# A quantised feed-forward block: the inner activations of twelve tiles turned by a DMA transpose instead of by TensorE

**Trace summary.** The page is one execution under the profiler, slowest core; times in us unless marked ns, Lnnn a source line. Parts: engine busy times, 40 slices in busy tenths (PEclk is TensorE's granted clock), DMA queues, the critical chain, the costliest instruction groups (busy, mean ns, idle before and its releaser), DMA issues.

```text
span 92.0 us, 1791 instructions
## 1 busy us (share of the span) xinstructions
PE 77.9 (85%) x578; PEld 38.5 (42%) x585; DVE 71.2 (77%) x160; ACT 70.6 (77%) x131; POOL 58.1 (63%) x55
## 2 busy tenths in 40 slices
PE   3998998665888899999999999999999779897820
PEld 1432820213343363635546362554636446442410
DVE  2079373639779879999998999999899999799840
ACT  6187067996999998998999899899989898833300
POOL 1000694497699896897989789798978983320000
PEclk9999999999999999999999999999999999999996
DMA  2999999999000003032030303203030320300372
GB/s 46 255 308 361 400 405 395 387 387 348 17 0 0 0 4 125 1 113 104 10 114 0 114 0 125 101 13 114 0 115 6 114 105 9 114 4 0 132 266 73
DMA packets 6490, 11.92 MB, mean 130 GB/s; under 512 B 752, under 2 KB 1264, under 8 KB 6480
## 3 DMA queue, kind: packets, MB, share of 16 engines
q1 hardware_dynamic: 6480, 11.79, 35.9%
HBM read 7.59 MB, written 4.19 MB: 128 GB/s over the span
## 4 chain that ended last, share of the span: by engine, by line
PE 53%; DVE 21%; ACT 9%; issue 7%; DMA 4%; POOL 2%; SPq 0%; DVEq 0%; POOLq 0%; ACTq 0%
PE bank L682 16%; PE bank L724 13%; PE bank L744 9%; PE bank L696 6%; DVE amax L578 5%; DMA mix<-mix_stack 4%; ACT xs L395 4%; PE bank L663 3%; PE bank L706 2%; ACT y L391 2%; DVE bank L492 2%; DVE mix L515 2%; DVE amax L487 2%; DVE glu L482 2%; PE bank L775 2%
## 5 line engine op out<-in xcount | busy, mean ns | idle before, releaser
L358 POOL TENSOR_TENSOR xs<-y,row_sb 128x1024 f32<-128x1024 bf16 (+1 forms) x16 | 33.9, 2122 | 2.5 <-ACT y L391 2.5
L724 PE MATMUL bank<-wd,qiT 128*128 128x512 bf16 x83 | 21.4, 388 | 2.5 <-ACT qiT L424 1.6
L395 ACT ACTIVATE xs<-xs,rscales 128x512 f32<-128x512 f32 x32 | 21.4, 723 | 1.6 <-DVE rscales L478 1.5
L682 PE MATMUL bank<-x_sb,blocks_all 32*32 32x512 f32 x128 | 18.3, 650 | 1.0 <-ACT y L391 0.6
L744 PE MATMUL bank<-wgu,qT 128*128 128x256 bf16 x128 | 17.2, 275 | 1.5 <-ACT qT L414 0.9
L578 DVE TENSOR_REDUCE amax<-xs 128x2 f32<-128x1024 f32 x15 | 18.2, 1213 | 0.3
L340 POOL TENSOR_TENSOR glu<-glu,row_sb 128x256 f32<-128x256 f32 x15 | 10.9, 728 | 9.1 <-ACT glu L419 7.7
L744 PEld LDWEIGHTS bank<-wgu,qT 128*128 128x128 bf16 x128 | 12.0, 96 | 8.5 <-ACT qT L441 2.1
L724 PEld LDWEIGHTS bank<-wd,qiT 128*128 128x128 bf16 x90 | 7.6, 96 | 18.2 <-ACT qiT L424 10.4
L441 ACT ACTIVATE qT<-bank 128x1024 bf16<-128x1024 f16 x14 | 14.2, 1016 | 0.4 <-PE bank L696 0.4
L696 PE MATMUL bank<-eyes,xs 128*128 128x128 f16 x128 | 10.8, 220 | 2.0 <-ACT xs L395 1.6
(11 more groups left out here) (66 smaller groups left out, 66.2 us busy)
## 6 DMA issues: line engine op xcount, KB each, us to landing
x_sb<-x SPq DMA_DIRECT2D x16, 256.0 KB, 9.0
out<-res SPq DMA_DIRECT2D x15, 256.0 KB, 2.1
wgu<-w_gate_up SPq DMA_DIRECT2D x2, 512.0 KB, 6.8
wd<-w_down SPq DMA_DIRECT2D x1, 512.0 KB, 4.9
row_sb<-rows SPq DMA_DIRECT2D x1, 512.0 KB, 6.8
mix<-mix_stack SPq DMA_DIRECT2D x1, 396.0 KB, 4.0
row_sb<-rows SPq DMA_DIRECT2D x1, 384.0 KB, 8.3
row_sb<-rows SPq DMA_DIRECT2D x1, 256.0 KB, 5.1
```

Source lines behind the costliest of these rows:

```text
L358: nc.gpsimd.tensor_tensor(xs[:, c % XS_BUFS, 0:halves], y[:, c % Y_BUFS, :].unsqueeze(1).broadcast_to((P, halves, H)), inv_gu[:, 0:halves] ...
L395: nc.scalar.activation(xs[:, c % XS_BUFS, half, :], xs[:, c % XS_BUFS, half, :], ACT.Copy, bias=ROUND_MAGIC, scale=gu_scale(rscales, c, ha ...
L682: last = nc.tensor.matmul(mix_ps[c % 2][quarter, :], blocks_all[quarter, c, :], x_sb[quarter, c, :], start=True, stop=True)
L724: last = nc.tensor.matmul(down_bank(c), qiT[:, c % 2, i, :], top_half(wd[:, n, i]), start=(n == 0 and i == 0), stop=(n == PARTS - 1 and i ...
```

**Old kernel.**

| what | value |
|---|---|
| median of 3 runs | 93.77 us (93.65 to 94.73) |
| the profiled execution: its own time, its span | 93.76 us, 92.0 us |
| busy: TensorE, VectorE, ScalarE, GpSimd | 77.9, 71.2, 70.6, 58.1 us |
| granted clock of TensorE over the span | 0.992 |
| the turn of rows in the chain of waits at 30.21, and eight steps later at 62.36 us | 4.02 us for a step |
| VectorE's gate products in the chain at 66.53, 70.45 and 74.37 us | 3.92 us for a step |
| ScalarE: the turned inter out of PSUM (L424, at 51.25 us) | 0.36 us |

**Task.**

```python
def _dynamic_quant(x, inv_smooth):
    xs = x.astype(jnp.float32) * inv_smooth
    scale = jnp.maximum(jnp.max(jnp.abs(xs), axis=-1, keepdims=True) / QMAX, 1e-08)
    q = jnp.clip(jnp.round(xs / scale), -QMAX, QMAX)
    return (q, scale)

x_flat = x.reshape(-1, H).astype(jnp.bfloat16)        # 2048 rows, H = 512, I = 256
qg, sg = _dynamic_quant(x_flat, inv_gate)
qu, su = _dynamic_quant(x_flat, inv_up)
gate_out = _quant_gemm(qg, sg, w_gate, s_wgate)       # (q @ w.T) * scale * w_scale
up_out = _quant_gemm(qu, su, w_up, s_wup)
inter = jax.nn.silu(gate_out) * up_out
inter = jnp.clip(inter, -SWIGLU_LIMIT, SWIGLU_LIMIT).astype(jnp.bfloat16)
qi, si = _dynamic_quant(inter, inv_inter)
out = _quant_gemm(qi, si, w_down, s_wdown)
```

**Patch.** For tiles 0 to 11 ScalarE writes the quantised inter as float16. The scales are in units of 2**-24, so that the integers are float16's smallest steps and the conversion rounds them. A DMA transpose, issued from SyncE's queue, turns the tile from `qi` into `qi_turned`, which down takes as it is. The turn on TensorE and the copy out of PSUM stay for tiles 12 to 15 alone. In TensorE's step down comes behind gate and up, its results alternate between two PSUM banks, and VectorE adds x one step later.

```diff
+UNIT = 2.0**-24
+ROUND_MAGIC = (1.5 * 2.0**23 + float(0x6600)) * UNIT
-           inter=4, xi=4, amax_i=5, scale_i=5, quant_i=5, turn_i=6, qiT=6, down=6, res=6)
+           inter=4, xi=4, amax_i=5, scale_i=5, quant_i=5, turn_i=5, down=6, res=7)
+    BY_TENSOR = LAST - 3
+    QI_BUFS, TURN_BUFS = 2, 3
+        qi = sb("qi", [P, QI_BUFS, I], FP16)
+        qi_turned = sb("qi_turned", [P, TURN_BUFS, IC, P], FP16)
         def down_bank(c):
+            if c < BY_TENSOR:
+                return bank[:, 6 + c % 2, :]
...
-            for c in range(T - 1):
-                wait_tile(sp, res_done, c)
-                sp.dma_start(out_tiles[c], res[:, c % RES_BUFS, :]).then_inc(out_stored[c % RES_BUFS], 16)
+            for s in range(LAG["turn_i"], T - 1 + LAG["res"]):
+                c = s - LAG["turn_i"]
+                if c < BY_TENSOR:
+                    wait_tile(sp, qi_done, c)
+                    wait_tile(sp, down_done, c - TURN_BUFS)
+                    sp.dma_start_transpose(qi_turned[:, c % TURN_BUFS], qi[:, c % QI_BUFS, :]).then_inc(inter_turned[c % TURN_BUFS], 16)
+                if has(s, "res"):
+                    c = s - LAG["res"]
+                    wait_tile(sp, res_done, c)
+                    sp.dma_start(out_tiles[c], res[:, c % RES_BUFS, :]).then_inc(out_stored[c % RES_BUFS], 16)
...
             def quantise_inter(c):
                 rscales_ready(act, c + SCALE_I_SLOT)
+                if c < BY_TENSOR:
+                    wait_turned(act, c - QI_BUFS)
+                    nc.scalar.activation(qi[:, c % QI_BUFS, :], xi[:, c % XI_BUFS, :], ACT.Copy,
+                                         scale=inter_scale(rscales, c)).then_inc(qi_done, 1)
...
-                if has(s, "qiT"):
-                    evict_qiT(s - LAG["qiT"])
...
             gate(LAST - 1)
+            add_x(BY_TENSOR - 1)
...
             def down(c, between=None):
-                wait_tile(pe, qiT_done, c)
+                if c < BY_TENSOR:
+                    wait_turned(pe, c)
+                    turned_c = qi_turned[:, c % TURN_BUFS]
+                else:
+                    pe.wait_ge(qiT_done, c - BY_TENSOR + 1)
+                    turned_c = qiT[:, c % 2]
...
-                if c < LAST - 2:
+                if c < BY_TENSOR:
+                    wait_tile(pe, res_done, c - 2)
+                elif c == BY_TENSOR:
                     wait_tile(pe, res_done, c - 1)
...
                     if has(s, "turn"):
                         turn_tile(s - LAG["turn"])
-                    if has(s, "turn_i"):
-                        turn_inter(s - LAG["turn_i"])
                     if has(s, "mix") and s > AHEAD:
                         mix_tile(s)
+                    if has(s, "gate_up"):
+                        gate_up(s - LAG["gate_up"], parts)
                     if has(s, "down"):
                         down(s - LAG["down"])
-                    if has(s, "gate_up"):
-                        gate_up(s - LAG["gate_up"], parts)
```

More of the change, by code:

```diff
@@ L22 @@
 HALF_OFFSET = 1536.0
-ROUND_MAGIC = 1.5 * 2.0**23 + float(0x6600)
+UNIT = 2.0**-24
+ROUND_MAGIC = (1.5 * 2.0**23 + float(0x6600)) * UNIT
 LAG = dict(mix=0, y=0, xs=1, amax=2, scale=2, quant=2, turn=3, qT=3, gate_up=3, gate=4, silu=4, siluw=4, up=4,
-           inter=4, xi=4, amax_i=5, scale_i=5, quant_i=5, turn_i=6, qiT=6, down=6, res=6)
+           inter=4, xi=4, amax_i=5, scale_i=5, quant_i=5, turn_i=5, down=6, res=7)
 SCALE_I_SLOT = LAG["scale_i"] - LAG["scale"]
@@ L214, in adaln_ffn_kernel @@
         qi_done = sem("qi_done")
+        inter_turned = [sem(f"inter_turned_{b}") for b in range(TURN_BUFS)]
         tri_done = sem("tri_done")
@@ L229, in wait_tile, with wait_turned @@
                 eng.wait_ge(s, c + 1)
+        def wait_turned(eng, c):
+            if c >= 0:
+                eng.wait_ge(inter_turned[c % TURN_BUFS], 16 * (c // TURN_BUFS + 1))
         def has(s, stage):
@@ L343, in smooth_inter @@
                 wait_tile(pool, inter_done, c)
-                wait_tile(pool, tri_done, c - XI_BUFS)
+                if c - XI_BUFS < BY_TENSOR:
+                    wait_tile(pool, qi_done, c - XI_BUFS)
                 nc.gpsimd.tensor_tensor(xi[:, c % XI_BUFS, :], inter[:, c % 2, :], inv_i, ALU.mult).then_inc(xi_done, 1)
@@ L414, in _ @@
             nc.scalar.activation(qT[:, 0, 0:HC].rearrange("p c n -> p (c n)"), turned(0, 0), ACT.Copy,
-                                 bias=-HALF_OFFSET).then_inc(qT_done, 1)
+                                 scale=UNIT, bias=-HALF_OFFSET * UNIT).then_inc(qT_done, 1)
             def silu(c):
@@ L421, in evict_qiT @@
             def evict_qiT(c):
-                wait_tile(act, tri_done, c)
-                wait_tile(act, down_done, c - 2)
+                act.wait_ge(tri_done, c - BY_TENSOR + 1)
+                if c - 2 >= BY_TENSOR:
+                    wait_tile(act, down_done, c - 2)
                 nc.scalar.activation(qiT[:, c % 2].rearrange("p c n -> p (c n)"), turned_inter(c), ACT.Copy,
-                                     bias=-HALF_OFFSET).then_inc(qiT_done, 1)
+                                     scale=UNIT, bias=-HALF_OFFSET * UNIT).then_inc(qiT_done, 1)
             def quantise_inter(c):
                 rscales_ready(act, c + SCALE_I_SLOT)
-                nc.scalar.activation(xi[:, c % XI_BUFS, :], xi[:, c % XI_BUFS, :], ACT.Copy, bias=ROUND_MAGIC,
-                                     scale=inter_scale(rscales, c)).then_inc(qi_done, 1)
+                if c < BY_TENSOR:
[3 more added lines that the diff above has]
+                else:
+                    nc.scalar.activation(xi[:, c % XI_BUFS, :], xi[:, c % XI_BUFS, :], ACT.Copy, bias=ROUND_MAGIC,
+                                         scale=inter_scale(rscales, c)).then_inc(qi_done, 1)
             for s in range(3, DRAIN):
@@ L475, in scale_slot @@
                 nc.vector.tensor_scalar(scales[:, slot, :, 0:2], amax[:, slot, :].unsqueeze(1).broadcast_to((P, 2, 3)),
-                                        1.0 / QMAX, SCALE_FLOOR, ALU.mult, ALU.max).then_inc(scale_done, 1)
+                                        1.0 / QMAX / UNIT, SCALE_FLOOR / UNIT, ALU.mult, ALU.max).then_inc(scale_done, 1)
                 dve.wait_ge(scale_done, slot + 1)
@@ L566, in _ @@
             wait_tile(dve, tr_done, 0)
-            nc.vector.tensor_scalar(qT[:, 0, HC:2 * HC].rearrange("p c n -> p (c n)"), turned(0, 1), -HALF_OFFSET, None,
-                                    ALU.add).then_inc(qT_up_done, 1)
+            nc.vector.tensor_scalar(qT[:, 0, HC:2 * HC].rearrange("p c n -> p (c n)"), turned(0, 1), -HALF_OFFSET, UNIT,
+                                    ALU.add, ALU.mult).then_inc(qT_up_done, 1)
             for s in range(3, DRAIN):
@@ L591, in _ @@
             gate(LAST - 1)
+            add_x(BY_TENSOR - 1)
             wait_tile(dve, tr_done, LAST)
-            nc.vector.tensor_scalar(qT[:, LAST % 2, HC:2 * HC].rearrange("p c n -> p (c n)"), turned(LAST, 1), -HALF_OFFSET, None,
-                                    ALU.add).then_inc(qT_up_done, 1)
+            nc.vector.tensor_scalar(qT[:, LAST % 2, HC:2 * HC].rearrange("p c n -> p (c n)"), turned(LAST, 1), -HALF_OFFSET, UNIT,
+                                    ALU.add, ALU.mult).then_inc(qT_up_done, 1)
             amax_inter(LAST - 2, xi_done)
@@ L611, in _ @@
             wait_tile(dve, inter_done, LAST)
-            wait_tile(dve, tri_done, LAST - XI_BUFS)
+            dve.wait_ge(tri_done, LAST - XI_BUFS - BY_TENSOR + 1)
             nc.vector.tensor_tensor(xi[:, LAST % XI_BUFS, :], inter[:, LAST % 2, :], inv_i, ALU.mult).then_inc(last_xi_done, LAST + 1)
@@ L702, in turn_inter @@
                 wait_tile(pe, qi_done, c)
-                wait_tile(pe, qiT_done, c - (1 if c < LAST - 2 else 2))
+                if c - 2 >= BY_TENSOR:
+                    pe.wait_ge(qiT_done, c - 2 - BY_TENSOR + 1)
+                elif c == BY_TENSOR:
+                    wait_tile(pe, res_done, c - 2)
                 rounded = low_fp16(xi[:, c % XI_BUFS, :])
@@ L723, in down @@
                             between()
-                        last = nc.tensor.matmul(down_bank(c), qiT[:, c % 2, i, :], top_half(wd[:, n, i]),
+                        last = nc.tensor.matmul(down_bank(c), turned_c[:, i, :], top_half(wd[:, n, i]),
                                                 start=(n == 0 and i == 0), stop=(n == PARTS - 1 and i == IC - 1))
@@ L770, in steps @@
                 wait_tile(pe, res_done, LAST - 3)
-                wait_tile(pe, qiT_done, LAST)
+                pe.wait_ge(qiT_done, LAST - BY_TENSOR + 1)
                 for m, cut in enumerate(LAST_HALVES):
```

**Predicted.** The prediction took TensorE's 4.02 us step as the bound, with VectorE's 3.92 us close behind. It summed 93.8 us, 0.9 for the order less the tail's gain, and 0.7 for the DMA to 95.4 us, range 93.2 to 99.0.

**After the run.** Run time went up by 2.2%.

The changed kernel takes 95.81 us (median of 4 runs, 95.6 to 96.13), the kernel before in the same comparison 94.25 us. The ratio is 1.022, with a 95% interval of 1.017 to 1.0271: it is slower by about 2%, and the interval leaves open whether by more or less than that. Runs come in a fast and a slow state, and the ratio is taken over fast ones alone, so it is not the quotient of the two medians (1.017). The prediction was 95.4 us, within 93.2 to 99.0.

The account below looks back on a forecast made before the run.

Parts of the forecast that it names:

- TensorE bounds the step before the change: In the steady part TensorE's matmuls run end to end and make the step, 4.02 us on average over eight steps.
- The new order opens the eviction of qT: Only mix's 0.99 us still hides ScalarE's 1.02 us eviction before gate-up; a step end to end becomes 4.10 us.
- VectorE needs 3.92 us a step: VectorE keeps all its work, so twelve steps can give at most 4.02 less 3.92, about 1 us in all.
- A transpose lands after an estimated 2.8 to 2.9 us: Landing of the DMA transpose before down: time beyond 2.2 to 2.8 us slack returns half per step, about 0.7 us.
- The way to clearly slower: Transpose lands only after 3.5 us, down stalls TensorE some 0.35 us in each of twelve steps: about 98.8 us.
- The tail gives back 0.3 us: In the tail, tile 14's gate comes ahead of a down, which gives back about 0.3 us.
- the order's term: Cost of down behind gate and up: +0.7 us over nine TensorE-bound steps, +0.5 over three VectorE-bound ones.
- the late landings': The forecast's term for down waiting on the DMA transpose, about 0.7 us in all.

**Why the prediction came near, and where its steps missed.**

The changed kernel is about 2% slower because two of its twelve transposes landed after 3.8 us instead of 2.3 to 2.4 us, and TensorE's down, which comes 2.8 us behind the issue, stood waiting: of the eleven steps between the fourth and the last row tile two took 4.86 and 5.20 us and the other nine 4.00 us. The two cost together 2.06 us of the 2.3 us by which the span of the profiled execution grew. With down one step later, so that nothing waits for a landing, and with the order within every step but the last as it was, the kernel took 93.66 us (ratio to the kernel before 0.9955), against 95.81 us (ratio 1.022).

- *TensorE bounds the step before the change, at 4.02 us.* Right for most of it: the mean of the eleven steps is 3.975 us.
- *The new order opens the eviction of qT, and a step becomes 4.10 us, 1.2 us in all.* The mechanism is what the chain shows: turn, eviction on ScalarE, gate-up, down. The size was wrong: a step is 4.00 us and the order costs 0.28 us. Down had been added with its full 1.46 us from the old chain, but behind gate-up it takes 1.35, and the eviction starts 0.02 and not 0.04 us behind the turn. Against what was possible the order costs more: with down a step later and ahead of gate-up again, so that the eviction is covered, the step is 3.83 us and the time 92.43 us, 1.2 us less than with down a step later alone.
- *VectorE needs 3.92 us a step, so at most about 1 us can be gained.* Wrong by 0.09 us a step. The last full step before the tail already showed 3.83 (gate at 70.45 and 74.28 us); the 3.92 of the step ahead of it held 0.09 us between the sum with x and the gate, as the gate-up product that the gate reads ended only at 70.42 us. The 92.43 us, ratio 0.9832, lie below the bound that this step set.
- *A transpose lands after an estimated 2.8 to 2.9 us, and what exceeds the slack of 2.2 to 2.8 us returns as half of it per step, 0.7 us in all.* This step failed in form. Even in its own terms, half of 0 to 0.7 us in twelve steps, it gives 0 to 4.2 us, and 0.7 us is a choice within that. The usual landing, 2.3 to 2.4 us, fits the slack and costs nothing. The cost comes from single late landings, and each is paid once: after the step of 5.20 us the next are 4.00 again. It measured 2.06 us, not 0.7. The way to clearly slower that was named, a landing after 3.5 us that stalls each of twelve steps, came in two steps alone.
- *The tail gives back 0.3 us.* 0.2 us by the spans: from the last turn of rows to the end 14.2 us before, 14.0 after.

The lines behind the third point, from the timeline of the kernel before:

```profile
69.80 0.62 PE L744 MATMUL bank<-wgu,qT 128*128 128x256 bf16 x4
70.45 0.48 DVE L482 SCALAR_TENSOR_TENSOR glu<-bank,scales,row_sb 128x256 f32<-128x256 f32 x1
74.28 0.48 DVE L482 SCALAR_TENSOR_TENSOR glu<-bank,scales,row_sb 128x256 f32<-128x256 f32 x1
```

That the total of 95.4 us is near 95.81 is luck: the order's term was 0.9 us too large and the late landings' 1.4 us too small.

What makes a landing late was tried as well. A plain copy of the same 64 KB was late just as often (three of twelve, up to 3.8 us instead of 1.8), so it is not the transposing. In six profiled executions 15 of 72 transfers were late, each with a packet of an instruction queue that began 0.4 to 1.8 us behind its issue, and no punctual one had a packet there; when longer programs moved the packets, other transfers were late. In one late case the last 4.1 KB, a sixteenth of the transfer, moved 0.5 us behind the rest. That one of the 16 DMA engines served the packet first and its share of the transfer after it would fit this case, but it was inferred from times, and it does not cover all: in another late case all bytes moved on time and only the landing came late (2.9 us), and in four the issue itself took 1.9 to 2.3 us instead of 1.17. So the traces show that the transfers behind whose issue such a packet begins are the late ones; by what path the packet delays them, and which engine's program it belongs to, stays open. The kernel before has as many of these packets in its trace (six on queue 8, four on queue 14), but between 34 and 70 us none of its engines waits for a transfer.

The Trainium skill's page "Runtime: NRT & Kernel Launch", section "Instruction fetch mechanics", says that engines' instruction memories are refilled in 16 KiB blocks by DMA while they run, and that the cost is mostly hidden. The trace agrees with the size on queue 8 (six packets, 0.10 MB; the four on queue 14 are of 8 KB). The measurement differs on the cost, if the packets are these refills: it falls on whoever waits for a transfer that meets one, here 2.06 us.

**What to carry to other kernels.**

When a DMA comes into a loop between two engines, set the distance to its consumer by the slowest landing of several, not by the median: here 2.4 us was usual and 3.8 us came twice in twelve, and one more step of lag took 2 us off. Before work is put behind another stage in an in-order queue, see what the old place covered: down had covered ScalarE's eviction of qT, and putting it back ahead was worth 0.17 us a step. A bound from an engine's step in the chain holds only if no wait is inside that step.

**What was not expected of the hardware.**

- SyncE is held 1.17 us by the issue of one 64 KB transpose, and 0.465 us by a plain copy of the same size; the landings are 2.3 to 2.4 and 1.8 us. The Trainium skill's page "Advanced Engine Details and Errata", section "X-Bar Transpose (TRN2)", says that transposing DMAs are as fast as regular ones; at this size the measurement differs, by some 0.5 to 0.6 us in the landing.
- Packets of the instruction queues run beside the kernel's transfers, and in six traces each 64 KB transfer with one that began 0.4 to 1.8 us after its issue landed 0.5 to 2.0 us later than usual; none of the other 57 landed more than 0.2 us later.
